# Softmax attention: four maxima banks in place of three, transposes in the ring of score banks, another layout of the weighing tiles, and the division moved to GpSimd

### What is the reference?

```python
xn = _layernorm(x, axis=-1)
s = _L1_attn_ref(xn, wq, wk, wv, wo, ...)
g = _silu(_L1_ffn_ref(xn, ...))
x = x + s * g

def _L1_attn_ref(...):            # 16 heads of 8 dimensions, 2 x 2048 tokens
    ...                           # q, k, v; norm and rotation of q and k
    q = q / math.sqrt(HEAD_DIM)
    scores = jnp.einsum('bqhd,bkhd->bhqk', q, k)
    attn = jax.nn.softmax(scores.astype(jnp.float32), axis=-1)
    out = jnp.einsum('bhqk,bkhd->bqhd', attn, v).reshape(b, s, HIDDEN)
    return out @ wo.T
```

### What does the change do?

VectorE's ring of maxima gets four banks in place of three. The bank that the transposes had for themselves is gone: the transposes of the shifts and of the sums take turns in the ring of three score banks. The four column tiles of a weighing step are now two heads by two halves of the queries, so that the sums take half a bank (256 columns), and even and odd key blocks are added where they accumulate. A copy by ScalarE of 128 x 256 in place of 128 x 512 takes them to SBUF, two small products in place of four turn them, and a second, new copy by ScalarE takes the turned 128 x 72 to SBUF. VectorE takes the reciprocal from there, two chunks late, and GpSimd, not VectorE, multiplies. Scores go two by two through the heads, and the order of the maxima follows. The diff, cut; of the removed lines of the engines' programs, which stand above, only "..." is left:

```diff
...
     for group in range(4):
-        head = group % 2
-        cols = k.sum_parity[:, 9 * head:9 * head + 9]
+        cols = k.sum_columns[:, 9 * group:9 * group + 9]
...
     nc = k.nc
     bank = k.bank
     NK = SEQ // P
     QC = SEQ // CHUNK
-    UNROLL = 2
+    NPAIRS = BATCH * PAIRS
+    NCHUNKS = NPAIRS * QC
     S = 2 * NK
+    WIDE = 1
+    PER_TILE = QC // WIDE
+    UNITS = 2 * TPC * PER_TILE
+    HALF = CHUNK // 2
     R = 3
+    MR = 4 // WIDE
+    S_BANK, M_BANK, O_BANK = 0, 3, 7
     PR = 16
-    S_BANK, M_BANK, O_BANK, T_BANK = 0, 3, 6, 7
-    AHEAD = 24
-    SHIFTS_AFTER = 6
-    EARLY = 4
-    NPAIRS = BATCH * PAIRS
+    G = 4
+    AHEAD = 20
+    FIRST_SCORES = G
+    SUMS_AT, SHIFTS_AT, COPY_AT = 12, 28, 4
+    NSUMS = 2 * TPC * (DK + 1)
+    GATHERED = TILES // (2 * QC)
     with ExitStack() as ctx:
         sem = stage_semaphores(k, ctx, "at_")
         sb = lambda name, shape, dt=F32: ctx.enter_context(nc.sbuf_tensor(f"at_{name}", shape, dt))
         queries, keys, values = k.queries, k.keys, k.values
         probs = k.shared[:, :].rearrange("p (n t) -> p n t", n=PR)
-        tops = sb("tops", [P, 2, 2 * TPC, QC])
+        tops = sb("tops", [P, 2, 2 * TPC, PER_TILE])
         neg = sb("neg", [P, 2 * TPC])
         left = sb("left", [P, 2, 2 * TPC])
         shift = sb("shift", [P, TPC, P], BF16)
-        sumsT = sb("sumsT", [P, CHUNK])
-        inv = sb("inv", [P, 2 * TPC])
+        sumsT = sb("sumsT", [P, 2, HALF])
+        inv = sb("inv", [P, 2, 2 * TPC])
+        sums_rows = sb("sums_rows", [P, 2, NSUMS])
         q_loaded, k_loaded = k.q_loaded, k.k_loaded
         block = ctx.enter_context(nc.Block())
-        GATHERED = TILES // (UNROLL * QC)
-        M_FREE, P_FREE, U_FREE, O_FREE, T_FREE = R, R, PR // 4, 1, 1
-        G = 4
-        ahead = Core()
-        ahead.turn = None
-        def two_on(n):
-            return Step(ahead.turn, n.per_turn, n.number + 2 - (0 if n.turn is None else n.per_turn))
-        def turns(eng, body):
-            for pair in range(NPAIRS):
-                ahead.turn = None
-                body(Step(None, 0, pair), Step(None, 0, pair * QC), pair % 2, pair == NPAIRS - 1)
+        head_of = lambda s: s // 2 % 2
+        keys_of = lambda s: s // G * 2 + s % 2
+        maximum_of = lambda a: (1 - head_of(a), a // (2 * QC), a // G * 2 % QC + a % 2)
+        head_rows = lambda h: slice(h * HEAD_ROWS, (h + 1) * HEAD_ROWS)
+        unit_bank = lambda u: M_BANK + u % MR * WIDE
+        turns = [("shifts", 0, 0)]
+        for n in range(NCHUNKS):
+            for s in range(S):
+                if s == SUMS_AT and n:
+                    turns.append(("sums", n - 1, 0))
+                if s == SHIFTS_AT and n + 1 < NCHUNKS:
+                    turns.append(("shifts", n + 1, 0))
+                turns.append(("score", n, s))
+        turns.append(("sums", NCHUNKS - 1, 0))
+        turn_of = {of: i for i, of in enumerate(turns)}
+        bank_of = lambda kind, n, s=0: S_BANK + turn_of[kind, n, s] % R
...
+            def normalise_sums(n):
+                pair, c = divmod(n, QC)
+                pool.wait_ge(sums_read, n + 1)
+                pool.wait_ge(inv_ready, n + 1)
+                of = sums_rows[:, n % 2, :].rearrange("p (t h e) -> p t h e", h=2, e=DK + 1)
+                to = attn[:, c * TPC:(c + 1) * TPC, pair * 2 * DK:(pair + 1) * 2 * DK]
+                nc.gpsimd.tensor_tensor(to.rearrange("p t (h e) -> p t h e", h=2), of[:, :, :, 0:DK],
+                                        bc(inv[:, n % 2, :].rearrange("p (t h) -> p t h", h=2).unsqueeze(3), [P, TPC, 2, DK]), ALU.mult).then_inc(attn_out, 1)
...
             pe.wait_ge(cleared, 1)
...
+            def free_bank(kind, n, s=0):
+                turn = turn_of[kind, n, s]
+                if turn >= R:
+                    before, m, t = turns[turn - R]
+                    if before == "score":
+                        pe.wait_ge(p_ready, m * S + t + 1)
+                    elif before == "shifts":
+                        pe.wait_ge(shift_in, 2 * (m + 1))
+                    else:
+                        pe.wait_ge(sums_read, m + 1)
+            def maximum(m, a):
+                pair, c = divmod(m, QC)
+                h, qt, kb = maximum_of(a)
+                if a == 0 and c == 0:
+                    for i, loaded in enumerate((q_loaded, k_loaded)):
+                        pe.wait_ge(loaded[pair % 2], 16 * LOADS[i] * (pair // 2 + 1))
+                u = m * UNITS + a // WIDE
+                if a % WIDE == 0 and u >= MR:
+                    pe.wait_ge(m_out, u - MR + 1)
                 rows = head_rows(h)
...
                 at = (c * TPC + qt) * P
...
+                mm = nc.tensor.matmul(bank[:, unit_bank(u) + a % WIDE, :], queries[pair % 2][rows, at:at + P],
+                                      keys[pair % 2][rows, kb * CHUNK:(kb + 1) * CHUNK], start=True, stop=True)
+                if a % WIDE == WIDE - 1:
+                    mm.then_inc(m_ready, 1)
             def shifts(m):
...
+                pe.wait_ge(shift_ready, m + 1)
+                free_bank("shifts", m)
+                out = bank[:, bank_of("shifts", m), :].bitcast(BF16)
                 for t in range(TPC):
                     mm = nc.tensor.transpose(out[:, t * P:(t + 1) * P], shift[:, t, :], k.identb[:, :])
                 mm.then_inc(shiftT_ready, 1)
...
+            def score(n, s):
+                pair, c = divmod(n, QC)
+                if s == 0:
+                    pe.wait_ge(shift_in, 2 * (n + 1))
+                free_bank("score", n, s)
+                rows = head_rows(head_of(s))
+                at = keys_of(s) * P
+                nc.tensor.matmul(bank[:, bank_of("score", n, s), :], keys[pair % 2][rows, at:at + P],
+                                 queries[pair % 2][rows, c * CHUNK:(c + 1) * CHUNK], start=True, stop=True).then_inc(s_ready, 1)
+            def weigh(n, g, half):
+                pair, c = divmod(n, QC)
                 if g == 0 and half == 0:
...
+                    if c == 0:
+                        pe.wait_ge(v_loaded, 2 * (pair + 1))
+                    if n:
+                        pe.wait_ge(sums_out, n)
+                pe.wait_ge(p_ready, n * S + G * g + 3 + half)
+                kt = 2 * g + half
+                for j in range(4):
+                    q, h = divmod(j, 2)
+                    s = G * g + 2 * h + half
+                    mm = nc.tensor.matmul(bank[32 * j:32 * j + 32, O_BANK, 0:HALF], values[pair % 2][:, kt, h, :],
+                                          probs[:, s % PR, q * HALF:(q + 1) * HALF], start=(kt == 0), stop=(kt == NK - 1),
                                           tile_position=(0, 32 * j), skip_group_check=True)
                 if half == 1:
                     mm.then_inc(p_used, 1)
...
+            def transposed_sums(n):
+                pe.wait_ge(sums_out, n + 1)
+                free_bank("sums", n)
+                out = bank[:, bank_of("sums", n), 0:NSUMS].rearrange("p (q t e) -> p q t e", q=2, t=2)
+                for t in range(2):
+                    mm = nc.tensor.matmul(out[:, :, t, :], sumsT[:, n % 2, t * P:(t + 1) * P],
+                                          k.sum_columns[:, :].rearrange("p (q e) -> p q e", q=2), start=True, stop=True)
+                mm.then_inc(turned, 1)
             for a in range(S):
...
+                maximum(0, a)
             for a in range(AHEAD):
...
+                maximum(1, a)
                 if a == AHEAD // 2:
...
+                    shifts(0)
+                if a >= AHEAD - FIRST_SCORES:
+                    score(0, a - (AHEAD - FIRST_SCORES))
+            for n in range(NCHUNKS):
+                last = n == NCHUNKS - 1
+                ahead = (n + 1) * S + AHEAD
+                for s in range(FIRST_SCORES, S if last else S + FIRST_SCORES):
+                    score(n + s // S, s % S)
+                    if ahead < NCHUNKS * S:
+                        maximum(*divmod(ahead, S))
+                        ahead += 1
+                    if s == SHIFTS_AT - 1 and not last:
+                        shifts(n + 1)
+                    if s == SUMS_AT - 1 and n:
+                        transposed_sums(n - 1)
+                    g = s // G - 1
+                    if s % G == 1 and g:
+                        weigh(n, g, 0)
+                    if s % G == 3:
+                        if g == 0:
+                            weigh(n, g, 0)
+                        weigh(n, g, 1)
+            for half in range(2):
+                weigh(n, S // G - 1, half)
+            transposed_sums(n)
         @block.scalar
         def _(act):
...
+            def take_shifts(m):
+                act.wait_ge(shiftT_ready, m + 1)
+                pair, c = divmod(m, QC)
                 for h in range(2):
                     rows = slice(h * HEAD_ROWS + SHIFT, h * HEAD_ROWS + SHIFT + PARTS)
...
+                    nc.scalar.activation(queries[pair % 2][rows, c * CHUNK:(c + 1) * CHUNK],
```

(148 more changed lines are left out.)

107 lines of the change are left out of this document (13 added, 94 removed).

### What does the profiler show before the change?

One profiled execution on the slowest core, in us unless ns is written; L12 is line 12 of the kernel. 1 busy time (PEld: TensorE's weight loads), 2 busy tenths in 40 slices (PEclk: granted clock), 3 DMA queues, 4 the chain that ended last, 5 costly groups with the idle time before them and its releaser, 6 DMA issues. The chain is left out here.

```text
span 2090.1 us, 42067 instructions
## 1 busy us (share of the span) xinstructions
PE 1788.5 (86%) x16365; PEld 769.2 (37%) x16365; DVE 1634.7 (78%) x2909; ACT 1470.4 (70%) x2809; POOL 303.9 (15%) x604
## 2 busy tenths in 40 slices
PE   4864879555599999999999999999999999999998
PEld 4544643433386233333233333333233333333334
DVE  3742437654455899999999999999999999999992
ACT  2102547323443588888888888888888888888888
POOL 2371027341030000000000000000000000001211
PEclk9887989566688799999999999999999999999999
DMA  7014111302021001001011010010100101001001
GB/s 244 21 53 115 47 46 52 95 30 60 0 30 52 1 2 17 15 4 17 1 17 17 1 17 5 14 17 2 17 8 11 17 1 17 11 7 22 17 11 51
DMA packets 64293, 61.84 MB, mean 30 GB/s; under 512 B 10752, under 2 KB 52736, under 8 KB 64096
## 3 DMA queue, kind: packets, MB, share of 16 engines
q1 hardware_dynamic: 57952, 46.56, 9.7%
q0 software_dynamic: 6144, 12.60, 2.0%
HBM read 23.21 MB, written 22.94 MB: 22 GB/s over the span
## 5 line engine op out<-in xcount | busy, mean ns | idle before, releaser
L1632 DVE TENSOR_REDUCE at_tops<-bank 128x1 f32<-128x512 f32 x2048 | 1263.9, 683 | 68.4 <-PE bank L1480 49.2
L1603 ACT ACTIVATE experts_then_probs<-bank 128x512 f32<-128x512 f32 x2048 | 1109.6, 598 | 139.9 <-PE bank L1497 113.2
L1480 PE MATMUL bank<-keys,queries 64*128 64x512 bf16 x2048 | 681.0, 389 | 23.6 <-DVE at_tops L1632 19.2
L1497 PE MATMUL bank<-queries,keys 64*128 64x512 bf16 x2048 | 650.1, 383 | 56.2 <-ACT experts_then_probs L1603 56.2
L1511 PE MATMUL bank<-experts_then_probs,values 128*32 128x256 f32 x8192 | 655.0, 391 | 12.2 <-ACT at_sumsT L1621 8.7
L1497 PEld LDWEIGHTS bank<-queries,keys 64*128 64x128 bf16 x2048 | 131.2, 93 | 509.9 <-ACT experts_then_probs L1603 362.5
L1511 PEld LDWEIGHTS bank<-experts_then_probs,values 128*32 128x32 f32 x8192 | 161.7, 108 | 326.5 <-ACT experts_then_probs L1603 193.4
L1480 PEld LDWEIGHTS bank<-keys,queries 64*128 64x128 bf16 x2048 | 169.9, 93 | 115.4 <-DVE at_tops L1632 83.8
L1428 POOL CAST at_shift<-at_neg 128x8 bf16<-128x8 f32 x64 | 14.0, 219 | 1238.3 <-DVE at_neg L1640 1238.3
L669 DVE COPY ep_weights<-WB 128x642 f32 x72 | 35.8, 497 | 91.4 <-DVE ep_slots L680 46.6
L1596 ACT ACTIVATE queries<-bank 3x512 bf16<-3x512 bf16 x128 | 75.4, 589 | 34.4 <-PE bank L1490 31.3
(11 more groups left out here) (252 smaller groups left out, 1588.2 us busy)
## 6 DMA issues: line engine op xcount, KB each, us to landing
queries<-query_parts SPq DMA_DIRECT2D x192, 32.0 KB
keys<-key_parts SPq DMA_DIRECT2D x192, 32.0 KB
sorted_pairs<-zeros SPq DMA_DIRECT2D x16, 288.0 KB, 3.7
ep_slots<-sorted_pairs SPq DMA_DIRECT2D x6, 768.0 KB, 9.2
made_of_pairs<-ep_slots SPq DMA_DIRECT2D x6, 768.0 KB, 4.1
sorted_tokens<-zeros SPq DMA_DIRECT2D x8, 312.0 KB, 3.4
x<-in_L_attn_x_dram SPq DMA_DIRECT2D x4, 512.0 KB, 6.4
experts_then_probs<-in_L_ffn_W_dram SPq DMA_DIRECT2D x1, 2048.0 KB, 9.8
```

Source lines behind the costliest of these rows:

```text
L1480: nc.tensor.matmul(bank[:, M_BANK + a % R, :], queries[par][rows, at:at + P], keys[par][rows, kb * CHUNK:(kb + 1) * CHUNK], start=True, st ...
L1497: nc.tensor.matmul(bank[:, S_BANK + s % R, :], keys[par][rows, (s // 2) * P:(s // 2 + 1) * P], queries[par][rows, c * CHUNK:(c + 1) * CHUN ...
L1603: nc.scalar.activation(probs[:, s % PR, :], bank[:, S_BANK + s % R, :], ACT.Exp).then_inc(p_ready, 1)
L1632: nc.vector.tensor_reduce(tops[:, m.number % 2, other_half_of(a) * TPC + a // 2 // QC, a // 2 % QC:a // 2 % QC + 1], bank[:, M_BANK + a % ...
```

### What were the times without the change?

| what | value |
|---|---|
| median of three runs | 2090.97 us (2089.95 to 2092.24) |
| the profiled execution: its own time, its span | 2091.87 us, 2090.1 us |
| busy in the span: TensorE matmul (PE), weight load (PEld) | 1788.5 us (86%), 769.2 us (37%) |
| busy in the span: VectorE (DVE), ScalarE (ACT), GpSimd (POOL) | 1634.7 us (78%), 1470.4 us (70%), 303.9 us (15%) |
| granted TensorE clock in the attention, 900 to 1800 us | 1.00 of full speed |

### What was predicted before the run?

The prediction took VectorE to bound the attention narrowly. 20.0 us of work plus 0.5 us idle make a 20.5 us chunk, 0.95 us less, times 64 is 61 us, so 2030 us; range 2000 to 2068.

### Did it help?

Run time went down by 5.1%.

The changed kernel takes 1983.41 us (median of four runs, 1982.3 to 1984.38), the kernel before 2090.74 us beside it: a ratio of 0.9486, 95% interval 0.9469 to 0.9502.

The account below looks back on a forecast made before the run.

Parts of the forecast that it names:

- odd jobs of the other engines: In each chunk: ScalarE's 1.20 us copy of the shifts and TensorE's 1.07 us turning of the sums leave VectorE waiting.
- 20.0 us as VectorE's work in a chunk: Attention, VectorE: work left per chunk once the 0.215 us multiplication is taken from it.
- 1998 us as the least the kernel could take: Whole kernel with no idle time left on VectorE: 2090 - 64 x 1.45 = about 1998 us.
- the multiplication at the 0.215 us of its row: VectorE, each chunk: moving the multiplication off this engine was claimed to take away 0.215 us of work.
- 0.5 us of idle time: VectorE, each chunk: idle time allowed to remain, given transposes holding a score bank and two weighing steps back to back.
- two products in place of four: TensorE's turning of the sums, each chunk: fewer products should halve its 1.07 us.
- strongest way to the other side: Shared ring: TensorE and ScalarE wait at both transposes, VectorE idles 1.8 us, chunk 21.8 us, 2113 us; chance of slower 0.09.
- the reciprocal's wait of 0.26 us: VectorE, each chunk: taking the reciprocal two chunks late was claimed to remove this 0.26 us wait.

### Why the direction was right and the size wrong

The main cause of the 107 us is that VectorE's 32 reductions of a chunk now run almost without a gap: VectorE idles 0.19 us a chunk in place of 1.26, and a chunk takes 19.67 us in place of 21.45. Three parts of the change are shown to bring it. The fourth maxima bank is the largest: without it the kernel took 2030.6 us in place of 1983.4, 47 us more. Halving the products that turn the sums is worth about 30 us: made twice over, which brings back their 1.07 us on TensorE, they cost 29 us with four banks and 30 us with three. Counting the score banks on, rather than starting anew in each chunk, is worth about 18 us (2048.5 against 2030.9 us with three maxima banks). Of the 60 us that the changed kernel with three maxima banks gains on the kernel before, the last two explain 30 + 18; some 13 us are left, or 17 within the attention, since the changed kernel's end takes 4 us longer. The smaller copies and the layout of the column tiles may account for them; they weren't tried alone, so this stays open. The parts were measured one at a time, and that they add up is argued, not shown.

- The prediction held that VectorE bounds the attention and that its idle time, 1.26 us a chunk, came from the odd jobs of the other engines by way of TensorE's queue. That was right in the main: with four banks VectorE is busy in 297 of 300 us, and the gaps of the other kernels, behind the shifts and behind the products, are ended by TensorE. Only 0.1 us of the idle time, VectorE's wait for its own last reduction at the end of a chunk, is of another kind, and it stands in the changed kernel too.
- It took 20.0 us as VectorE's work in a chunk, the busy time less the multiplication, and so 1998 us as the least the kernel could take. This step failed. The changed kernel's chunk takes 19.67 us, of which 0.19 us are idle, so the work is 19.5 us. Busy time also counts the uncovered end ahead of each gap: a reduction lasts 0.683 us, but in an unbroken run one starts every 0.598 us. In a chunk of the kernel before, four reductions and the reciprocal stood ahead of a gap (one of 0.09 us lies inside the run of 16, too small for the view); in the changed kernel one reduction does. These four more ends, 4 x 0.085 = 0.34 us, counted as work; what makes up the rest of the 0.5 us wasn't taken apart. The trace of before already showed it: seven reductions in 4.28 us start (4.28 - 0.683) / 6 = 0.60 us apart. 32 of those, with the two small instructions of about 0.12 us each from start to start and one end, make 19.5 us.
- The Trainium skill, in Perfetto Trace Analysis, section Optimizing Scalar/DVE Operations, says of the fixed data-access overhead of a ScalarE or VectorE instruction that the profile shows about twice of what it keeps the engine busy, since the half that acknowledges the writes overlaps with the next instruction. The trace agrees that there is such an overlap: 0.085 of the 0.683 us that a reduction lasts.
- The prediction priced the multiplication at the 0.215 us of its row, 14 us in all. Put back on VectorE in the changed kernel it cost 5.4 us: its end, too, lies over the start of the next reduction, which it delays by 0.13 us and not by 0.215, and a part of the price came back behind the last reduction, where the kernel took 2.9 us less.
- It let 0.5 us of idle time remain in a chunk; 0.19 us remain. Of the two stretches in which TensorE brings no maxima, the fourth bank bridges that behind the shifts, where three banks left 0.20 us idle, and all but 0.09 us of that behind the products, where they left 0.29. With three banks VectorE was busy in 290.7 of 300 us, and a chunk took 20.43 us, of which 0.63 were idle: 0.44 us of the 0.76 us by which the chunks differ are idle time, and 0.32 us are busy time that the unbroken run saves.
- The Trainium skill, in Perfetto Trace Analysis, section Optimization Strategy, reads the same gap repeated on the engine that should be saturated as a sign that there may not be enough SBUF or PSUM for the next tile. The trace agrees: with one bank more, the gap behind the shifts is gone and that behind the products falls from 0.29 to 0.09 us.
- The prediction counted on "two products in place of four" to halve the 1.07 us, but gave this no price of its own. It is 0.62 us now, and this alone is worth about 30 us, since the maxima behind the products wait for all of it. Four banks don't bridge the longer products either: made twice, they raise VectorE's gap in this place from 0.09 to 0.55 us.
- It overlooked the numbering of the score banks. Before, the first score of each chunk waited for the last score but one (0.68 us of TensorE), right behind the copy of the shifts, because a ring of three began anew after 32 scores. That is 18 us.
- Its strongest way to the other side, that the shared ring makes TensorE and ScalarE wait for each other, didn't happen: with the transposes in a bank of their own the kernel took 2030.9 us, with the shared ring 2030.6 us, both with three maxima banks.
- It counted the reciprocal's wait of 0.26 us as a gain. With three maxima banks it is none: with VectorE reading the turned sums out of PSUM and waiting for them, as before, the kernel took 2029.3 us, against 2030.9 us. There VectorE would have waited for TensorE in the same place.

In sum a chunk was forecast at 20.0 + 0.5 = 20.5 us and takes 19.48 + 0.19 = 19.67 us. Over 64 chunks the 0.8 us between them are about 51 us; the 4 us that the end takes longer make it the 47 us between 2030 and 1983.

### What carries over to other kernels?

The least time of an engine is worked out from the distance between starts in an unbroken run, not from its busy time: busy time counts the end of an instruction that the next one would have covered, and every gap that goes takes such an end with it. Where one engine's queue feeds another through a ring of banks, look for the stretch of the producer's queue that holds nothing for the consumer, and compare it with what the ring holds; as long as the consumer runs dry there, a longer odd job in that stretch counts in full (here 0.45 us a chunk cost 29 us), and one bank more gives back what it bridges. And look in a diff for what a ring does at the loop's edge: a ring whose depth doesn't divide the loop's count, begun anew in each turn, is shorter there, by one for three banks and 32 scores.

### What did the runs show of the hardware that was not expected?

On VectorE consecutive instructions overlap at their ends: reductions of 128 x 512 out of PSUM last 0.683 us and start 0.598 us apart, and a multiplication of 128 x 64, listed with 0.215 us, delays the next reduction by 0.13 us.
